# One-hot keys of a graph convolution laid out slot by slot, each written by its own VectorE instruction

## The chip, the core and the metric

The kernel runs on one core of a Trainium2 chip. The metric is the time of one execution on the device, in microseconds (us), as the median of repeated runs. Five engines work side by side on that core: TensorE (PE in the rows; its weight loads are PEld), VectorE (DVE), ScalarE (ACT), GpSimd (POOL) and SyncE (SP, which here issues DMAs). Each engine takes its instructions in order and waits on semaphores.

## The reference

`x` has 1250 rows of 1024 numbers; 40000 edges (`src`, `dst`) connect the rows, sorted by `dst`, whose density falls with its number. Cut to what matters:

```
y   = layernorm(x)
deg = count of dst (+ self loop);  isd = 1/sqrt(deg)
A[d, s] = number of edges s -> d, plus the identity
h   = relu( (isd * A * isd) @ y @ W1 + b1 )          # 1024 -> 1500
x   = x + (isd * A * isd) @ h @ W2 + b2              # 1500 -> 1024
then an FFN layer: layernorm, x @ W.T, a small routed low-rank term, x = x + result
```

The segment sums over edges are done as products with the dense matrix `A`, which the kernel first builds on the chip. The change is in that building.

## The kernel before, in words

**Building A.** The 40000 edges lie in 313 chunks of 128. The nodes are cut into 40 windows of 32 (`W`, line 44). For each window a fixed number of slots is set aside (line 69), 418 in all (`NSLOT`): 54 for the first window, then 24, 19, 16 and so on down to 7 for most of the later ones. A slot is one chunk of 128 edges as far as it touches that window. For each slot TensorE multiplies two one-hot matrices over the 128 edges (line 1427): `src_hot` (128 edges x 128 low bits of the source, the stationary operand) and `key_hot` (128 edges x 320 keys, the moving operand, where a key is the source's tile number times 32 plus the place of `dst` in the window). The products of one window add up in one PSUM bank, of three in turn, and ScalarE copies the bank to `adj` (`take`, line 1061).

**The two one-hots.** `src_hot`: SyncE brings three rows of features per 24 slots with small DMAs (line 440, two buffers), TensorE makes scores of 8 slots (`scores`, line 1377, 8 matmuls of 128 columns, two slot groups ahead), ScalarE applies a relu and writes 8 one-hots at once (`source_hots`, line 1090, a ring of 48 slots). `key_hot`: VectorE writes the keys of 4 slots (`KG`) with one compare (line 659), into a ring of 16 slots (`KRING`, four groups); it waits for TensorE to have used a group (`key_used`) before it writes over it. TensorE waits for `key_made` at every fourth slot. Inside a group the four slots are the innermost dimension, so that the compare has a stride of one and the 320 keys of one slot, which TensorE reads, lie 8 bytes apart.

**What lies beside it.** VectorE takes the layernorm sums of x tiles 5 to 9 between the first 33 key groups (`x_stats`, line 636, at groups 4, 11, 18, 25, 32); ScalarE takes those of tiles 0 to 4 (line 1003), two squares of W1, and `adj`. Once the windows of a tile are done, TensorE sums its degrees and ScalarE copies them out (`degree_out`, line 1046; by lines 120 to 133 tiles 1, 3, 5 and 7 come out at key groups 45, 65, 82 and 96 of 105, that is at slots 180, 260, 328 and 384). GpSimd works in four batches of two tiles (`sources`, line 500): it waits for the degrees of both tiles, computes factors in nine instructions on two columns (`factors`, line 391), scales two tiles of x (`x_val`, line 494, 128x1024 numbers each), and subtracts the high halves of earlier tiles (`source_lo`, line 480): none in the first batch, one in the second, two in the third, three in the fourth. The next stage (T1, line 1502: `A` times the scaled x) starts on TensorE once GpSimd's low halves of tiles 0 to 5 are there. In that stage W1 is read twice through two staging buffers on SyncE's queue, squared and split on ScalarE and VectorE.

**The start.** GpSimd makes constants, among them the table `key_iota` (line 473, 1280 numbers), then clears `feat_rows` (line 477, 6144 numbers) and the rest matrix (line 516, 6400 numbers). VectorE meanwhile cuts the edges' numbers into parts (lines 582 to 620).

The tiles are carved by hand out of four large SBUF arenas, so that `src_hot`, `key_hot` and most others have the name `arena` in the rows; lines tell them apart. A path for other edge counts (`long_path`) isn't taken here.

Of the kernel before, what the change touches and what calls it, by code (L numbers as in the profile page):

```python
# [21 lines left out]
ALU = mybir.AluOpType  # L22
ACT = mybir.ActivationFunctionType
F32 = mybir.dt.float32
# [4 lines left out]
P = 128  # L29
# [29 lines left out]
KG = 4  # L59
# [90 lines left out]
def build(nc, x, src_rows, dst_rows, ranges, line, member, W1, b1, W2, b2, WT, WpdT, bp, simT, temp, WuT, out):  # L150
    with ExitStack() as ctx:
# [53 lines left out]

        c = Carve(arena4, A4)
        src_hot = c.take(SRING * P).rearrange("p (s n) -> p s n", s=SRING)
        key_hot = c.take(KRING * KEYS).rearrange("p (g n s) -> p g n s", s=KG, n=KEYS)
        feat = c.take(3 * CROWS).rearrange("p (j k e) -> p j k e", j=CG, k=3)
        feat_blk = c.take(3 * NBLK * P).rearrange("p (b k e) -> p b k e", b=NBLK, k=3)  # L210
        keys = c.take(2 * CROWS).rearrange("p (h j e) -> p h j e", h=2, j=CG)
        pick_slot = c.take(CG * NSLOT).rearrange("p (j s) -> p j s", j=CG)
        member_sb = c.take(NSLOT + NSLOT % 2 + 2)[:, 0:NSLOT + 1]
        start16, ends16 = c.take(2), c.take(2 * CG).rearrange("p (k j) -> p k j", k=2)
        slot_key = c.take(NG * KG)
        key_iota = c.take(KG * KEYS).rearrange("p (n s) -> p n s", s=KG)
        key_col = c.take(CROWS, F32)
        src_col = c.take(CROWS, F32)
        c = Carve(arena4, A4)
# [238 lines left out]
        def _(gp):  # L458
# [11 lines left out]
                        allow_small_or_imprecise_dtypes=True).then_inc(S_["consts"], 1)  # L470
            for o, v in ((zero16[:], 0.0), (ones16[:], 1.0), (ones[:], 1.0)):
                gp.memset(o, v).then_inc(S_["consts"], 1)
            gp.iota(key_iota, [[1, KEYS], [0, KG]], base=0, channel_multiplier=0,
                    allow_small_or_imprecise_dtypes=True).then_inc(S_["iota_made"], 1)
            gp.wait_ge(S_["cleared"], 6)
            gp.dma_start(b1c, b1).then_inc(S_["b1_in"], 16)
# [94 lines left out]
        def _(dve):  # L571
# [75 lines left out]
            def short_path():  # L647
                link = Link(dve, "link_fast")
                dve.wait_ge(S_["turned"], 1)
                if NG * KG > NSLOT:  # L650
                    V.memset(slot_key[:, NSLOT:], 0.0)
                V.tensor_copy(slot_key[:, 0:NSLOT], bank[4][:, 0:NSLOT]).then_inc(S_["turned_used"], 1)
                dve.wait_ge(S_["turned_used"], 1)
                for g in range(NG):
                    for t in BN_AT.get(g, ()):
                        x_stats(t, link)
                    if g * KG >= KRING:
                        dve.wait_ge(S_["key_used"], g - KRING // KG + 1)
                    V.tensor_tensor(key_hot[:, g % (KRING // KG)], key_iota,  # L659
                                    slot_key[:, KG * g:KG * g + KG].unsqueeze(1).to_broadcast([P, KEYS, KG]),  # L660
                                    ALU.is_equal).then_inc(S_["key_made"], 1)

            def long_path():

                link = Link(dve, "link_slow")
                for i, c in enumerate((key_col, src_col)):
                    dve.wait_ge(S_["turned"], i + 1)
                    V.tensor_copy(c[:, 0:CROWS], bank[4 + i][:, 0:CROWS]).then_inc(S_["turned_used"], 1)
                dve.wait_ge(S_["turned_used"], 2)
                with dve.Fori(0, NWIN) as w:  # L670
                    with dve.Fori(0, NCH) as c:
                        dve.wait_ge(S_["slow_used"], w * NCH + c + 1)
                        V.tensor_scalar(src_hot[:, 0, :], key_iota[:, 0:P, 0], src_col[:, bass.ds(c, 1)], None,
                                        ALU.is_equal)
                        V.tensor_scalar(key_hot[:, 0, :, 0], key_iota[:, :, 0], win_key[:, bass.ds(w, 1)],
                                        key_col[:, bass.ds(c, 1)], ALU.add, ALU.is_equal)\
                            .then_inc(S_["slow_made"], 1)
                for t in range(ACT_STATS, NT):
                    x_stats(t, link)
# [638 lines left out]
        def _(pe):  # L1318
# [48 lines left out]
            with pe.If(bad == 0):  # L1367
# [45 lines left out]
                for w in range(NWIN):  # L1413
                    j = w % WBANKS
                    if w >= WBANKS:
                        pe.wait_ge(S_["adj_made"], w - WBANKS + 1)
                        if w - WBANKS in REST_WINS:
                            pe.wait_ge(S_["rest_made"], w - WBANKS + 1)
                    for n in range(WFIRST[w], WFIRST[w + 1]):
                        if n % KG == 0:  # L1420
                            if n % SG == 0 and n // SG + AHEAD < NSG:
                                scores(n // SG + AHEAD)
                            for g in DEG_AT.get(n // KG, ()):
                                degrees(g, (adj, adj_rest) if g < REST_TILES else (adj,))
                            pe.wait_ge(S_["src_made"], n // SG + 1)
                            pe.wait_ge(S_["key_made"], n // KG + 1)
                        ins = T.matmul(bank[j][:, 0:KEYS], src_hot[:, n % SRING, :],  # L1427
                                       key_hot[:, n % KRING // KG, :, n % KG],
                                       start=(n == WFIRST[w]), stop=False, skip_group_check=True)
                        if n % KG == KG - 1:  # L1430
                            ins.then_inc(S_["key_used"], 1)
                    close_window(j, w % WPT, w // WPT)
                    if w - 1 in REST_WINS:
                        subtract(w - 1, (w - 1) % WBANKS)
# [6 lines left out]
            with pe.Else():  # L1441
                pe.wait_ge(S_["feat_made"], 3)
                pe.wait_ge(S_["keys_ready"], 2)
                pe.wait_ge(S_["slots_picked"], 1)
                for i, parts in enumerate(((keys[:, 0], keys[:, 1]), (feat[:, :, 2],))):
                    for j in range(CG):
                        for h, v in enumerate(parts):
                            ins = T.matmul(bank[4 + i][:, j * P:(j + 1) * P], v[:, j, :], ident16[:],
                                           start=(h == 0), stop=(h == len(parts) - 1))
                    ins.then_inc(S_["turned"], 1)  # L1450
                pe.sem_inc(S_["slow_used"], 1)

                def slow_windows(g):
                    for j in range(WPT):
                        w = WPT * g + j
                        open_window(j)
                        with pe.Fori(0, NCH) as c:
                            pe.wait_ge(S_["slow_made"], w * NCH + c + 1)
                            T.matmul(bank[j][:, 0:KEYS], src_hot[:, 0, :], key_hot[:, 0, :, 0], start=False, stop=True,
                                     skip_group_check=True).then_inc(S_["slow_used"], 1)  # L1460
                        close_window(j, j, g)
                        subtract(w, j)

                slow_windows(0)
                with pe.Fori(1, NT) as g:
                    pe.wait_ge(S_["rest_made"], WPT * g)
                    slow_windows(g)
                for g in range(NT):
                    degrees(g, (adj, adj_rest))
                pe.wait_ge(S_["rest_made"], NWIN)  # L1470
# [276 lines left out]
```

## Time and profile before

| what | value |
|---|---|
| median of 3 runs | 848.22 us (847.72, 850.02, 848.22) |
| profiled execution, first to last instruction | span 847.7 us, 10902 instructions; no other time is given for that execution |
| TensorE busy | 799.1 us (94%), granted clock 0.979 on the mean |
| VectorE, ScalarE, GpSimd busy | 365.7, 334.6, 107.8 us |
| groups of line 1427 (products of the slots) | 129.0 us busy, 418 matmuls |
| groups of line 659 (keys) | 92.7 us busy, 105 instructions, idle 46.3 us before them, nearly all for TensorE |

How to read it: busy time of a group merges what overlaps, while its mean is the time of one instruction from start to end, with the filling of the pipeline. So the step from one instruction to the next is read from a run of several: the length of the run less one mean, by one fewer than their number. "Idle before, releaser" says how long the engine stood still ahead of a group and who ended that.

### The profile page before, as it was taken

What the parts mean: (1) busy time and instruction counts of PE and PEld (TensorE: products, weight loads), DVE (VectorE), ACT (ScalarE), POOL (GpSimd) and SP (SyncE); (2) the same over time, 40 slices, a digit from 0 to 9 for tenths busy, and PEclk for the clock granted to TensorE, in tenths of its full rate; (3) what the DMA queues carried; (4) which work ended last, traced back from release to release, by engine and by line L of the source; (5) the groups of instructions that cost most, each with busy time, mean ns of one, the idle gap of its engine ahead of it and who ended that gap; (6) DMA issues with size and microseconds to landing.
All of it is one profiled execution on the core that took longest, in us unless ns stands there. A gap on an engine that the chain in (4) does not pass through costs nothing.

```text
span 847.7 us, 10902 instructions
## 1 busy us (share of the span) xinstructions
PE 799.1 (94%) x4346; PEld 415.1 (49%) x4346; DVE 365.7 (43%) x709; ACT 334.6 (39%) x639; POOL 107.8 (13%) x113
## 2 busy tenths in 40 slices
PE   2999999989799799999999999999979999989997
PEld 0455555545355455555554444445435567534443
DVE  7776666763336411123431100100675656953221
ACT  1665556526645375565661312411223226300000
POOL 8002342630000000000000000000560010210000
PEclk9999999989899899999999999999989999989999
DMA  8000000033523422212310012200921013011111
GB/s 300 6 4 3 5 21 22 2 157 97 166 75 109 154 66 84 87 56 75 115 60 20 14 63 75 75 13 1 390 65 64 1 51 109 1 50 50 49 50 44
DMA packets 20695, 60.40 MB, mean 71 GB/s; under 512 B 4282, under 2 KB 7139, under 8 KB 20380
## 3 DMA queue, kind: packets, MB, share of 16 engines
q1 hardware_dynamic: 18396, 46.51, 17.1%
q0 software_dynamic: 2240, 13.05, 3.8%
q8 instruction: 44, 0.72, 0.3%
q14 instruction: 15, 0.12, 0.1%
HBM read 50.83 MB, written 8.40 MB: 70 GB/s over the span
## 4 chain that ended last, share of the span: by engine, by line
PE 76%; DVE 10%; ACT 6%; DMA 4%; issue 2%; POOL 1%; SPq 0%; ACTq 0%; DVEq 0%; POOLq 0%
PE psum L1571 18%; PE psum L1548 17%; PE psum L1427 13%; PE psum L1661 10%; PE psum L1599 8%; DMA stage<-in_W 4%; PE psum L1487 3%; PE psum L1390 3%; DVE arena L734 2%; ACT junk L1164 2%; DVE arena L886 1%; ACT arena L1044 1%; ACT arena L1161 1%; ACT junk L1022 1%; PE psum L1591 1%
## 5 line engine op out<-in xcount | busy, mean ns | idle before, releaser
L1548 PE MATMUL psum<-arena 128*128 128x417 f16 (+3 forms) x864 | 156.9, 343 | 4.5 <-DVE arena L755 4.5
L1571 PE MATMUL psum<-arena 128*128 128x512 f16 (+1 forms) x720 | 155.9, 379 | 0.0
L1427 PE MATMUL psum<-arena 128*128 128x320 f16 x418 | 129.0, 459 | 0.1
L1548 PEld LDWEIGHTS psum<-arena 128*128 128x128 f16 (+1 forms) x864 | 86.8, 101 | 73.6 <-DVE arena L755 4.9
L659 DVE TENSOR_TENSOR arena<-arena 128x1280 f16<-128x1280 f16 x105 | 92.7, 897 | 46.3 <-PE psum L1427 46.2
L1571 PEld LDWEIGHTS psum<-arena 128*128 128x128 f16 (+1 forms) x720 | 72.2, 100 | 82.7
L1661 PE MATMUL psum<-arena 128*128 128x512 f16 (+1 forms) x480 | 107.6, 385 | 0.6 <-DVE arena L903 0.6
L1487 PE MATMUL psum<-adj,arena 128*128 128x417 f16 (+2 forms) x480 | 90.4, 350 | 3.3 <-issue 3.3
L1599 PE MATMUL psum<-arena,adj 128*128 128x512 f16 (+3 forms) x400 | 89.9, 385 | 0.0
L1661 PEld LDWEIGHTS psum<-arena 128*128 128x128 f16 (+1 forms) x480 | 48.8, 102 | 57.9 <-issue 3.6
L1487 PEld LDWEIGHTS psum<-adj,arena 128*128 128x128 f16 (+1 forms) x480 | 47.8, 100 | 44.7 <-issue 8.7
L812 DVE TENSOR_TENSOR arena<-val,arena 128x512 f16<-128x512 f32 (+1 forms) x20 | 13.8, 692 | 127.6 <-ACT arena L1242 127.6
L1097 ACT ACTIVATE arena<-psum 128x1024 f16<-128x1024 f32 (+1 forms) x53 | 53.4, 1011 | 35.2 <-PE psum L1390 34.6
L1427 PEld LDWEIGHTS psum<-arena 128*128 128x128 f16 x418 | 42.0, 110 | 47.8 <-issue 47.0
L1599 PEld LDWEIGHTS psum<-arena,adj 128*128 128x128 f16 (+3 forms) x400 | 40.8, 102 | 46.0 <-issue 2.8
L788 DVE TENSOR_TENSOR arena<-val,arena 128x417 f16<-128x417 f32 (+3 forms) x36 | 21.4, 594 | 94.9 <-ACT arena L1202 94.8
L734 DVE SCALAR_TENSOR_TENSOR arena<-stage,small,arena 128x768 f16<-128x768 f32 (+3 forms) x40 | 43.1, 1106 | 40.7 <-ACT arena L1044 40.6
L966 DVE SCALAR_TENSOR_TENSOR arena<-psum,small,arena 128x512 f32<-128x512 f32 (+1 forms) x40 | 27.6, 745 | 65.2 <-PE psum L1661 46.2
L1239 ACT ACTIVATE val<-psum,small 128x512 f32<-128x512 f32 (+1 forms) x20 | 13.6, 679 | 98.3 <-PE psum L1571 96.6
L1044 ACT ACTIVATE arena<-stage,small 128x768 f16<-128x768 f32 (+3 forms) x40 | 35.7, 928 | 26.7 <-DMA stage<-in_W 25.7
L1022 ACT ACTIVATE junk<-stage 128x1024 bf16<-128x1024 f32 (+3 forms) x44 | 37.9, 862 | 19.1 <-DMA stage<-in_W 12.1
L1199 ACT ACTIVATE val<-psum,cols,small 128x417 f32<-128x417 f32 (+3 forms) x36 | 24.8, 688 | 41.4 <-PE psum L1548 32.4
(243 smaller groups left out, 673.1 us busy)
## 6 DMA issues: line engine op xcount, KB each, us to landing
stage<-in_W SPq DMA_DIRECT2D x32, 384.0 KB, 3.2
stage<-in_W SPq DMA_DIRECT2D x22, 512.0 KB, 3.3
arena<-in_x SPq DMA_DIRECT2D x18, 512.0 KB, 10.4
stage<-in_WT SPq DMA_DIRECT2D x12, 512.0 KB, 3.6
out<-arena POOLq DMA_DIRECT2D x9, 512.0 KB, 2.9
adj_rest_dram<-arena POOLq DMA_DIRECT2D x1, 3200.0 KB, 11.4
arena<-adj_rest_dram POOLq DMA_DIRECT2D x1, 3200.0 KB, 14.5
stage<-in_WpdT SPq DMA_DIRECT2D x16, 135.5 KB, 2.3
```

Of the source, the lines that this page charges most:

```text
L659: V.tensor_tensor(key_hot[:, g % (KRING // KG)], key_iota, slot_key[:, KG * g:KG * g + KG].unsqueeze(1).to_broadcast([P, KEYS, KG]), ALU.i ...
L734: V.scalar_tensor_tensor(lo[0:m], src, pw[0:m, p:p + 1], hi[0:m], ALU.mult, ALU.subtract)\
L966: ins = V.scalar_tensor_tensor(o, bank[q + j][0:m, :], scale, x2[0:m, t, j * 512:(j + 1) * 512] if first else o, ALU.mult, ALU.add)
L1022: A(junk[0:m, 0:n], src[0:m, 0:n], ACT.Square, accum_out=ss[0:m, q:q + 1])\
L1044: A(hi[0:m], src, ACT.Copy, scale=pw[0:m, p:p + 1]).then_inc(S_["stage_hi"], 1)
L1097: A(src_hot[:, q:q + n, :].rearrange("p s n -> p (s n)"), score[g % 2][:, 0:n * P], ACT.Relu)\
L1427: ins = T.matmul(bank[j][:, 0:KEYS], src_hot[:, n % SRING, :], key_hot[:, n % KRING // KG, :, n % KG], start=(n == WFIRST[w]), stop=False, ...
L1487: ins = T.matmul(bank[3 * (f % 2) + j][:, 0:n], xp[0:m, t, f * P:(f + 1) * P], adj[0:m, t, n0:n0 + n], start=(t == 0 and p == 0), stop=(la ...
L1548: ins = T.matmul(bank[3 * (mt % 2) + j][0:m, 0:n], w1_slot[mt][:, wp, k, 0:m], t1T[tp][:, k, n0:n0 + n], start=(k == 0 and q == 0), stop=( ...
L1571: ins = T.matmul(bank[2 * (t % 3) + j][0:m, :], hT[hp][0:K, k, t * P:t * P + m], w2_slot[k][0:K, wp, j * 512:(j + 1) * 512], start=(k == 0 ...
L1599: ins = T.matmul(bank[2 * ((t + 1) % 3) + j][0:m, :], a[0:K, s, t * P:t * P + m], z[p][0:K, s, j * 512:(j + 1) * 512], start=(first and p ...
L1661: ins = T.matmul(bank[q0 + j][0:m, :], yp[:, k, t * P:t * P + m], wp[:, k, j * 512:(j + 1) * 512], start=(k == 0 and q == 0), stop=(k == F ...
```

## The change

The keys of one slot become contiguous (`key_hot` has the slot outside and the key inside), the table `key_iota` shrinks from 1280 to 320 numbers, the slots' keys (`slot_key`) are kept as 32-bit numbers, and one compare of two 1280-element tensors per four slots becomes one compare per slot of the table with a number per partition. The last instruction of a group raises `key_made`. A `memset` of two spare columns goes. In the untaken path only the views change.

```diff
-        key_hot = c.take(KRING * KEYS).rearrange("p (g n s) -> p g n s", s=KG, n=KEYS)
+        key_hot = c.take(KRING * KEYS).rearrange("p (g s n) -> p g s n", s=KG, n=KEYS)
...
-        slot_key = c.take(NG * KG)
-        key_iota = c.take(KG * KEYS).rearrange("p (n s) -> p n s", s=KG)
+        slot_key = c.take(NSLOT, F32)
+        key_iota = c.take(KEYS)
...
-            gp.iota(key_iota, [[1, KEYS], [0, KG]], base=0, channel_multiplier=0,
+            gp.iota(key_iota, [[1, KEYS]], base=0, channel_multiplier=0,
...
-                if NG * KG > NSLOT:
-                    V.memset(slot_key[:, NSLOT:], 0.0)
-                V.tensor_copy(slot_key[:, 0:NSLOT], bank[4][:, 0:NSLOT]).then_inc(S_["turned_used"], 1)
+                V.tensor_copy(slot_key, bank[4][:, 0:NSLOT]).then_inc(S_["turned_used"], 1)
...
-                    V.tensor_tensor(key_hot[:, g % (KRING // KG)], key_iota,
-                                    slot_key[:, KG * g:KG * g + KG].unsqueeze(1).to_broadcast([P, KEYS, KG]),
-                                    ALU.is_equal).then_inc(S_["key_made"], 1)
+                    for n in range(KG * g, min(KG * g + KG, NSLOT)):
+                        ins = V.tensor_scalar(key_hot[:, g % (KRING // KG), n % KG, :], key_iota, slot_key[:, n:n + 1],
+                                              None, ALU.is_equal)
+                    ins.then_inc(S_["key_made"], 1)
...
                         ins = T.matmul(bank[j][:, 0:KEYS], src_hot[:, n % SRING, :],
-                                       key_hot[:, n % KRING // KG, :, n % KG],
+                                       key_hot[:, n % KRING // KG, n % KG, :],
                                        start=(n == WFIRST[w]), stop=False, skip_group_check=True)
```

## Rows read from the trace of the kernel before

**Rows 1.** Chain that ended last: start us, us, what; slots' products, then the next stage.

```profile
27.54 2.27 PE psum L1427 x8
30.26 2.27 PE psum L1427 x8
...
170.92 4.19 POOL arena L484 x2
...
176.53 7.57 PE psum L1487 x30
```

**Rows 2.** Group of the keys, 25 to 178 us: busy us, mean ns, idle before and releaser.

```profile
L659 DVE TENSOR_TENSOR arena<-arena 128x1280 f16<-128x1280 f16 x103 | 91.2, 899 | 46.3 <-PE psum L1427 46.2
```

**Rows 3.** Busy us by stretch: PE, PEld, DVE, ACT, POOL (instructions), clock, DMA.

```profile
22.70:90.23 67.53, 66.24 (x433) 34.26 (x432) 46.77 (x74) 43.41 (x68) 4.36 (x7) 1.00 0.02 4
90.23:117.74 27.51, 27.51 (x189) 14.31 (x187) 16.76 (x20) 16.25 (x24) 7.47 (x12) 1.00 0.07 18
117.74:143.16 25.42, 25.42 (x176) 13.19 (x175) 16.81 (x19) 15.99 (x24) 10.50 (x12) 1.00 0.07 19
143.16:163.18 20.02, 19.90 (x142) 10.25 (x141) 15.33 (x15) 12.35 (x19) 12.38 (x13) 1.00 0.01 3
163.18:176.53 13.35, 9.73 (x67) 4.59 (x65) 7.60 (x7) 6.36 (x14) 12.57 (x14) 0.90 0.01 2
```

**Rows 4.** Chain that ended last: matmuls of a later stage that read contiguously.

```profile
452.89 124.37 PE psum L1571 x576
```

**Rows 5.** VectorE: timeline (start us, us of the run) and groups (busy us, mean ns).

```profile
187.73 1.64 DVE L706 TENSOR_SCALAR val<-ident,cols 128x128 f32<-128x128 f32 x8
...
665.28 1.14 DVE L875 TENSOR_SCALAR row_bc<-row_bc,gate 128x256 f32<-128x256 f32 x4
...
L706 DVE TENSOR_SCALAR val<-ident,cols 128x128 f32<-128x128 f32 x10 | 2.1, 271 | 1.6 <-PE psum L1529 1.6
...
L875 DVE TENSOR_SCALAR row_bc<-row_bc,gate 128x256 f32<-128x256 f32 x4 | 1.1, 349 | 0.0
...
13.06 1.76 DVE L614 TENSOR_SCALAR arena<-psum,chunk_row 128x418 f16<-128x418 f32 x3
...
22.71 3.03 DVE L659 TENSOR_TENSOR arena<-arena 128x1280 f16<-128x1280 f16 x4
```

**Rows 6.** VectorE timeline: first and last instruction of one tile's sums.

```profile
25.67 1.28 DVE L641 BATCH_NORM_STATS2 small<-arena 128x6 f32<-128x512 f32 x2
...
27.29 0.14 DVE L645 TENSOR_SCALAR cols<-small 128x1 f32<-128x1 f32 x1
```

**Rows 7.** GpSimd timeline: first instruction of the first and the fourth batch.

```profile
90.23 0.69 POOL L396 TENSOR_SCALAR cols<-cols 128x2 f32<-128x2 f32 x1 [12.90 <-ACT cols L1050]
...
163.18 0.79 POOL L396 TENSOR_SCALAR cols<-cols 128x2 f32<-128x2 f32 x1 [6.87 <-ACT cols L1050]
```

**Rows 8.** GpSimd's scaling of x, line 497: count, ns min/median/max, first and last start.

```profile
L497 POOL TENSOR_SCALAR arena<-arena,cols x8: 1198/1478/2414, 94.9 to 169.2; 128x1024 f32<-128x1024 f32 x8
```

**Rows 9.** GpSimd and VectorE timelines in the third batch.

```profile
151.51 4.80 POOL L484 TENSOR_TENSOR arena<-arena 128x1024 f16<-128x1024 f32 x2
...
151.57 5.43 DVE L659 TENSOR_TENSOR arena<-arena 128x1280 f16<-128x1280 f16 x2 [1.01 <-PE psum L1427]
```

**Rows 10.** GpSimd and VectorE timelines at the start.

```profile
3.62 2.82 POOL L473 IOTA arena<- 128x1280 f16 x1
...
7.09 5.25 POOL L477 MEMSET arena<- 128x6144 f16 x1
12.40 5.53 POOL L516 MEMSET arena<- 128x6400 f32 x1
...
14.75 3.39 DVE L617 TENSOR_SCALAR arena<-arena 128x384 int32<-128x384 int32 x1
```

**Rows 11.** SyncE timeline: the three feature DMAs of 24 slots.

```profile
35.73 2.30 SPq L440 DMA_DIRECT2D arena<-arena  x3
```

**Rows 12.** Chain that ended last, stage T1: a load of W1.

```profile
199.39 4.45 DMA stage<-in_W
```

More of the change, by code:

```diff
@@ L672, in long_path @@
                         dve.wait_ge(S_["slow_used"], w * NCH + c + 1)
-                        V.tensor_scalar(src_hot[:, 0, :], key_iota[:, 0:P, 0], src_col[:, bass.ds(c, 1)], None,
+                        V.tensor_scalar(src_hot[:, 0, :], key_iota[:, 0:P], src_col[:, bass.ds(c, 1)], None,
                                         ALU.is_equal)
-                        V.tensor_scalar(key_hot[:, 0, :, 0], key_iota[:, :, 0], win_key[:, bass.ds(w, 1)],
+                        V.tensor_scalar(key_hot[:, 0, 0, :], key_iota, win_key[:, bass.ds(w, 1)],
                                         key_col[:, bass.ds(c, 1)], ALU.add, ALU.is_equal)\
@@ L1458, in slow_windows @@
                             pe.wait_ge(S_["slow_made"], w * NCH + c + 1)
-                            T.matmul(bank[j][:, 0:KEYS], src_hot[:, 0, :], key_hot[:, 0, :, 0], start=False, stop=True,
+                            T.matmul(bank[j][:, 0:KEYS], src_hot[:, 0, :], key_hot[:, 0, 0, :], start=False, stop=True,
                                      skip_group_check=True).then_inc(S_["slow_used"], 1)
```

## The prediction

> **What bounds the kernel now.** I looked first at the chain of waits: from 27.5 to about 162 us it is a row of the slots' products (line 1427) eight at a time, and it then passes through GpSimd (lines 396 to 484) to the first product of stage T1 at 176.5 [rows 1]. Eight products take 2.27 us, 0.284 each, and the next eight begin 2.72 us after the first [rows 1]; the 0.45 us between are the scores. Then the view by stretch, cut where GpSimd's four batches begin, the first at 90.23 and the fourth at 163.18 [rows 7], which are slots 180, 260, 328 and 384: TensorE is busy nearly all of the first four stretches, VectorE and ScalarE about two thirds [rows 3]. So TensorE sets the time here, and VectorE waits 46 us for it [rows 2]. Elsewhere a matmul that reads contiguously takes 124.37/576 = 0.216 us for 512 columns [rows 4], so 0.135 for 320: the strided one is 2.1 times as dear.
>
> **The change part by part.**
>
> *The matmul.* 418 products fall from 0.284 to 0.135. With the scores eight slots then need 8 x 0.135 + 0.45 = 1.53 us instead of 2.72: TensorE would give up 62 us, and stops being the bound. The rest asks what is late next.
>
> *The key.* One compare per 4 slots (0.76 us, 3.03/4 [rows 5]) becomes four instructions with a number per partition. Two rows have that form on SBUF, in 32 bits: 128 elements at a step of (1.64 - 0.271)/7 = 0.196 us, 256 at (1.14 - 0.349)/3 = 0.264 [rows 5]. That is 0.128 us fixed and 0.53 ns an element. From PSUM the form needs 1.76/3 = 0.59 us or a little less for 418, some 1.0 to 1.1 ns an element behind the same fixed part, so a single SBUF tensor is read at twice that rate; and the old compare, two tensors in 16 bits, runs at 0.59 ns [rows 5], a doubling that comes with 16 bits. A key has both, one SBUF tensor and 16 bits. With both doublings it costs 0.128 + 320 x 0.265 ns = 0.213 us, with one 0.298, with none 0.128 + 320 x 1.03 ns = 0.458. I take 0.213, since either doubling is seen alone and they use different things; the other two are kept as bounds. So VectorE pays 0.85 us per four slots where it paid 0.76: it gets slower, and becomes the bound. The Trainium skill (VectorE: DVE Perf Modes, the section on the TRN2 errata) prices such an instruction at 58 cycles plus a quarter of its elements, 0.144 us at 0.96 GHz by estimate; by it the end would be that of the ScalarE case below, but the fixed part of the rows is dearer, and the rows are used.
>
> *The port.* A VectorE instruction can stand still while GpSimd works: line 617, 384 elements, lasts 3.39 us, until GpSimd's memset is over [rows 10]; two old compares took 5.43 us while GpSimd subtracted two tiles [rows 9]. I take it that a key waits out GpSimd's long instructions, with one key passing between two of them: 1.2 us for a scaling (the least of eight [rows 8]), 2.1 for a subtraction (4.19/2 [rows 1]). The nine small instructions of a batch cost VectorE between nothing and 2.8 us (if each holds up the keys for as long as it lasts, less one key passing each); I take 0.7, near the low end, since the old compares ran through them at their usual length. TensorE has a ring of 16 keys against this, but with VectorE as the bound it is empty.
>
> *The start.* The table takes a quarter of 2.82 us, so GpSimd's two memsets, back to back from 7.09 to 17.93, move 2.1 us ahead [rows 10]. VectorE's casts at 5.05, which now slip in before the first, can then be caught behind it, to about 10.3; line 617 in turn no longer waits its 3 us. Bounds: 2 us gained, 2 lost; I take 1 us lost. The PSUM copy of slot_key writes 32 bits instead of 16, at the same count: nothing, and the memset that goes was 1 element.
>
> *Queues and DMAs.* No DMA is added or moved. SyncE's three feature DMAs need 2.30 us to issue [rows 11], and there are four slot groups between a buffer's release and its next use, 4 x 1.5 to 1.7 us: covered, with some 4 us for landing.
>
> *The sum, stretch by stretch* (VectorE's work, if ScalarE's busy time is less):
> - To slot 180: keys begin at 22.7 + 1; 184 keys x 0.213 = 39.2; five tiles' sums, 1.76 each (25.67 to 27.43 [rows 6]), 8.8. End 71.7. ScalarE, which starts with the first scores some 1.5 us ahead of 27.5 and has 43.4 us of work [rows 3], would end near 69.5. Against 90.2: 18.5 gained.
> - To 260: 80 keys 17.0, two scalings 2.4, small 0.7: 20.1 against 27.5, ScalarE 16.3. 7.4 gained.
> - To 328: 14.5 + 2.4 + 2.1 + 0.7 = 19.7 against 25.4. 5.7 gained.
> - To 384: 11.9 + 2.4 + 4.2 + 0.7 = 19.2 against 20.0. 0.8 gained.
> - The last 13.35 us are GpSimd's own chain (busy 12.57 [rows 3]): unchanged.
>
> Together 32.4 us. Behind it nothing changes: T1's pace comes from W1's loads (4.45 us for one in the chain [rows 12]), whose buffers are freed by squares inside T1, so it moves as a whole. 847.7 - 32.4 = 815.3 us; the median stands 0.5 above the profiled span, so **816**.
>
> **The rivals.**
> *Only one doubling (slower).* At 0.298 a key the stretches are 87.3, 26.9, 25.5 and 24.0: 0.6 us lost in all, and 6.9 with the small instructions at their full 2.8; 849 to 855, say 852. The place is VectorE's key, the price 0.085 us on each; it decides from about 0.30 us a key, where the four stretches add up to the old 163.2. With no doubling, 0.458: stretch one ends at 116.8, and without any port waits the loss is 47 us, 895. Against it: both doublings show in rows of their own; for it: no row shows them together.
>
> *The port costs little, ScalarE bounds.* If keys pass beside GpSimd, the stretches are 71.7, 17.0, 16.0 (ScalarE [rows 3]) and 12.4 (GpSimd's own work): 46 us gained, 802; with some waiting in both directions 804. For it: the small instructions did not lengthen the compares. Against it: 5.43 us for two.
>
> *The port is dearer than I took it.* Small instructions at 2.8 us give back 6 us, and TensorE then stands still for some 2 to 4 us at each subtraction. Its clock was 1.00 in all four stretches and fell to 0.90 in the last, with 3 us idle [rows 3]; at the lower level of 1.2 GHz a slot costs 0.38 us, and some 10 us in that state lose another 2 to 4 us. 825 to 840.
>
> *The stride isn't the cause (no gain).* If the matmul stays at 0.284, TensorE's stretches stay as they are, VectorE's 20.1 and 19.7 hide under them: 849, by the start alone. The Trainium skill (SBUF — State Buffer, Specifications) asks for two hits per 16-byte line for full bandwidth; a step of 8 bytes has them, and by that rule this is the outcome. The trace differs: same weights, same type, 0.284 against 0.135 worked out from contiguous reads [rows 1, 4].
>
> **How the numbers follow.** The forecast (key 0.21, port shared) 0.62; ScalarE bounds 0.17; one doubling or none 0.12; dearer port 0.05; stride not the cause 0.04. The range 801 to 836 takes in the first two and part of the dearer port, and leaves about 0.18 out. A measurement here can tell 0.3% (2.5 us) from no change. Faster: the first two, the dearer port and a little of one doubling, 0.85. Same: most of the stride case and the low end of one doubling, 0.06. Slower: the rest of those, 0.09.
>
> **What would show it.** Right: line 1427's matmuls at a step near 0.136 us; 418 compares at a step near 0.21 when nothing holds them; TensorE waiting for VectorE's key line with VectorE busy nearly throughout from 23 to 140 us; single keys of over 1 us beside lines 497 and 484; GpSimd's batches beginning near 72, 92, 112 and 131, T1 near 144. Wrong: keys at 0.3 or more, or matmuls still at 0.28; ScalarE busy throughout would mean the port is cheap; T1's own length changed would mean the end does not move as a whole.

## The result, and the profile after

The changed kernel takes **811.9 us** (median of four runs, 808.7 to 813.3) where the kernel before takes 848.7 (847.7 to 850.0): a ratio of 0.956 [0.953, 0.958], 36.8 us less. The forecast was 816 with 801 to 836. The execution profiled below has a span of 808.8 us and a time of its own of 811.4.

The page's two groups of the stage, line 1426 being the old 1427 and line 658 the old 659 (columns: busy us, mean ns | idle time ahead of them, and what ended most of it):

```profile
L658 DVE TENSOR_SCALAR arena<-arena 128x320 f16<-128x320 f16 x418 | 102.1, 324 | 0.8 <-PE psum L1426 0.8
...
L1426 PE MATMUL psum<-arena 128*128 128x320 f16 x418 | 74.3, 307 | 14.4 <-DVE arena L658 12.3
```

VectorE waited 46 us for TensorE [rows 2]; now it waits 0.8, and TensorE waits 12.3 for VectorE. The bound has changed sides. By stretch, cut where GpSimd's four batches begin and at T1's first product (columns as in rows 3):

```profile
22.70:72.61 49.91, 43.08 (x444) 30.59 (x443) 49.16 (x217) 42.80 (x68) 4.04 (x7) 1.00 0.02 5
72.61:91.34 18.73, 17.07 (x186) 12.14 (x184) 18.73 (x80) 15.47 (x24) 7.37 (x12) 1.00 0.06 13
91.34:111.98 20.64, 17.17 (x181) 12.65 (x180) 20.64 (x79) 15.59 (x25) 9.46 (x12) 0.92 0.12 36
111.98:130.00 18.02, 13.74 (x135) 9.91 (x133) 17.60 (x55) 11.71 (x19) 11.64 (x14) 0.81 0.02 3
130.00:140.72 10.72, 5.46 (x66) 3.99 (x64) 6.55 (x22) 5.84 (x14) 9.95 (x14) 0.98 0.01 2
```

The third busy time of each row is VectorE's: 49.2 of 49.9 us, then all of 18.7 and 20.6. Against rows 3 the five stretches gave back 17.6, 8.8, 4.8, 2.0 and 2.6 us, 35.8 in all. The chain that ended last says the same in order of time (start us, us, what):

```profile
27.85 0.56 PE psum L1426 x4
...
36.18 5.98 DVE arena L658 x28
...
59.16 65.99 DVE arena L658 x252
...
130.00 0.22 POOL cols L396
...
133.80 2.38 POOL arena L497 x2
136.17 4.18 POOL arena L484 x2
140.35 0.38 issue
140.72 6.99 PE psum L1486 x30
```

Where rows 1 had a row of TensorE's products, there is one of VectorE's keys. 28 keys take 5.98 us, **0.2136 each**; 252 take 65.99, where 53.8 would be 252 x 0.2136. The other 12 us are seen in the timeline (start us, us of the run):

```profile
3.61 0.40 POOL L473 IOTA arena<- 128x320 f16 x1
...
9.98 5.55 POOL L516 MEMSET arena<- 128x6400 f32 x1
...
17.93 0.35 DVE L617 TENSOR_SCALAR arena<-arena 128x384 int32<-128x384 int32 x1
...
29.22 1.25 PE L1426 MATMUL psum<-arena 128*128 128x320 f16 x8
...
60.83 0.21 POOL L491 TENSOR_SCALAR cols<-cols 128x10 f32<-128x10 f32 x1 [45.30 <-ACT junk L1010]
...
75.97 0.37 POOL L398 TENSOR_TENSOR cols<-cols 128x2 f32<-128x2 f32 x1
...
95.90 7.27 DVE L658 TENSOR_SCALAR arena<-arena 128x320 f16<-128x320 f16 x16
...
96.23 3.19 POOL L497 TENSOR_SCALAR arena<-arena,cols 128x1024 f32<-128x1024 f32 x2
...
99.39 2.19 POOL L484 TENSOR_TENSOR arena<-arena 128x1024 f16<-128x1024 f32 x1
```

Sixteen keys beside two scalings and one subtraction last 7.27 us; alone they take 3.5. GpSimd's small instructions (all but the power of line 383, which takes 0.7 us and more by itself) pass in 0.2 to 0.6 us. And eight products last 1.25 us, one on the mean 0.307: a step of (1.25 - 0.307)/7 = 0.135.

Of the 38.9 us between the two profiled spans, 35.8 lie ahead of T1's first product (176.53 to 140.72), 0.9 in T1, and 3.1 far behind, in the last big stage of products (line 1661, now 1660); 0.9 go the other way between. In that last stage, after the same two stops of TensorE (1.5 and 1.33 us, with ten small products between them), the chain of the kernel before shows

```profile
751.24 1.89 PE psum L1674 x4
...
753.12 12.65 PE psum L1661 x48
```

and that of the changed kernel

```profile
715.48 1.04 PE psum L1673 x4
716.51 10.36 PE psum L1660 x48
```

In the profile of before the granted clock had fallen there (0.57 on the mean from 750 to 756 us, so mostly at the lower of its two levels, 1.2 GHz), in the other it had not (1.00 from 714.5 to 720.5). These 3.1 us come or stay away as a whole, and not with the change: of the runs below, the contiguous keys of 384 gain them, and the contiguous keys of 448 do not.

### The profile page after: what moved, and what is told of

It is laid out like the page before. It is cut to its first block, busy times and chain, and to the rows that moved or that the text cites. A ratio compares the mean times of both kernels' runs of the same rounds, so it can differ in the third digit from the quotient of the medians.

```text
span 808.8 us, 11214 instructions
## 1 busy us (share of the span) xinstructions
PE 741.4 (92%) x4346; PEld 406.3 (50%) x4346; DVE 376.7 (47%) x1021; ACT 331.6 (41%) x639; POOL 101.5 (13%) x113
## 4 chain that ended last, share of the span: by engine, by line
PE 63%; DVE 23%; ACT 7%; DMA 4%; issue 2%; POOL 1%; SPq 0%; ACTq 0%; DVEq 0%; POOLq 0%
PE psum L1570 19%; PE psum L1547 18%; DVE arena L658 11%; PE psum L1660 10%; PE psum L1598 9%; DMA stage<-in_W 4%; PE psum L1486 3%; DVE arena L733 2%; ACT junk L1163 2%; DVE arena L885 1%; ACT arena L1043 1%; ACT arena L1160 1%; ACT junk L1021 1%; PE psum L1590 1%; DVE arena L584 1%
## 5 line engine op out<-in xcount | busy, mean ns | idle before, releaser
L658 DVE TENSOR_SCALAR arena<-arena 128x320 f16<-128x320 f16 x418 | 102.1, 324 | 0.8 <-PE psum L1426 0.8
L1426 PE MATMUL psum<-arena 128*128 128x320 f16 x418 | 74.3, 307 | 14.4 <-DVE arena L658 12.3
L1238 ACT ACTIVATE val<-psum,small 128x512 f32<-128x512 f32 (+1 forms) x20 | 13.6, 678 | 98.1 <-PE psum L1570 96.4
L1426 PEld LDWEIGHTS psum<-arena 128*128 128x128 f16 x418 | 35.9, 99 | 33.8 <-issue 17.9
```

The costliest lines, as they stand in the source:

```text
L658: ins = V.tensor_scalar(key_hot[:, g % (KRING // KG), n % KG, :], key_iota, slot_key[:, n:n + 1], None, ALU.is_equal)
```

## The experiments

Each stands against the changed kernel (811.9 us, T1's first product at 140.72). Times are medians; a ratio is to the kernel before, run beside it. The price of a key is read as above, from a row of 28 in the chain.

**1. The layout alone.** Keys contiguous, but one compare of two tensors for four slots, as before.

```diff
-  for n in range(KG * g, min(KG * g + KG, NSLOT)):
-      ins = V.tensor_scalar(key_hot[:, ..., n % KG, :], key_iota, slot_key[:, n:n + 1], None, ALU.is_equal)
-  ins.then_inc(S_["key_made"], 1)
+  V.tensor_tensor(key_hot[:, g % (KRING // KG)], key_iota.unsqueeze(1).to_broadcast([P, KG, KEYS]),
+                  slot_key[:, KG * g:KG * g + KG].unsqueeze(2).to_broadcast([P, KG, KEYS]),
+                  ALU.is_equal).then_inc(S_["key_made"], 1)
```

> The keys stay contiguous, but one VectorE compare of two tensors writes four slots, as in the kernel before (the second tensor is each slot's key, repeated along the 320 keys). The matmul should read at a step of 0.136 us as in the changed kernel, whatever writes the keys. What four keys cost tells the form apart: at the old compare's 0.59 ns an element 0.76 us for 1280 elements, 0.19 us a key, a little less than the 0.213 of the change, and the time would be some 5 to 10 us below the changed kernel's 812. If the doubling of 16 bits goes with the repeated operand (1.03 ns an element, the end without any doubling), 1.38 us for four, 0.35 us a key: the stretch to slot 180 would take 184 x 0.35 + 8.8 = 72 us from 22.9 (to about 95), stage T1 would begin near 190, and the whole would be about 862 us, slower than the kernel before. Theory: the change needs both of its parts, so the second. Rival: the layout alone gives the gain, so the first.

880.0 us, 1.036 [1.034, 1.038]. In its timeline,

```profile
28.91 1.25 PE L1427 MATMUL psum<-arena 128*128 128x320 f16 x8
...
76.83 37.37 POOL L491 TENSOR_SCALAR cols<-cols 128x10 f32<-128x10 f32 x1 [61.29 <-ACT junk L1011]
```

and in its chain

```profile
30.27 9.81 DVE arena L659 x7
```

eight products take the 1.25 us of the changed kernel, and four keys 1.40: 0.35 a key, the end without any doubling. So the gain on the matmul is the layout's, and in this kernel the form of the compare is needed to keep it. But the whole is 18 us above the 862 expected, and the second row shows something that no theory held: a GpSimd instruction on 128 x 10 numbers lasted 37 us.

**2. The form alone.** One compare per slot, keys interleaved by four as before, a step of 8 bytes.

```diff
-  ins = V.tensor_scalar(key_hot[:, g % (KRING // KG), n % KG, :], key_iota, ...
+  ins = V.tensor_scalar(key_hot[:, g % (KRING // KG), :, n % KG], key_iota, ...
```

> One compare with a number per partition for each slot, as in the change, but the keys interleaved four by four as before, so that a compare writes and a matmul reads at a step of 8 bytes. Theory (the matmul's gain comes from the contiguous reads, and one doubling of the key from contiguous writes): the matmul's step is back at 0.284 us, a key costs 0.298 (0.128 + 320 x 0.53 ns) instead of 0.213, and the whole takes 849 to 860 us, not faster than the kernel before (848.7). With no doubling left (0.458 a key) about 895. Rival (the matmul's step was set by something else, or writing at a step costs nothing): a matmul's step of 0.136 or a key at 0.213; if both, 812.

895.2 us, 1.054 [1.053, 1.056]. Timeline, then chain:

```profile
29.94 2.43 PE L1426 MATMUL psum<-arena 128*128 128x320 f16 x8
```

```profile
42.30 10.22 DVE arena L658 x28
```

The products are back at (2.43 - 0.46)/7 = 0.28 (the page's mean of one is 0.459). A key costs 0.36, between the two ends given, not 0.298. Again line 491 stood for 37.7 us, and the first small instruction of the later batches (line 396) for 18.0, 14.7 and 8.8.

**3. A step of 4 bytes.** Slots interleaved by two; the diff is as above with `n % KG // 2, :, n % 2`.

> The keys of two slots are interleaved, so a compare writes and a matmul reads at a step of 4 bytes; the rest is the changed kernel. It shows how the matmul's price goes with the step: 0.136 us at 2 bytes (the change), 0.284 at 8 (before). If any step but 2 costs the double, 0.284 at 4 bytes as well. If the price grows with the bytes passed over, something like 0.19. If only reads that leave a 16-byte line after two elements are slowed, 0.136. A key written at that step: 0.298 if the doubling is lost with any step, 0.213 if not. The whole: with 0.298 and 0.284 as in the run at 8 bytes, 849 to 860; with 0.298 and 0.136 to 0.19 some 845 to 855, VectorE bounding; with 0.213 a key and 0.19 about 812.

870.4 us (one run). Timeline and chain:

```profile
28.93 1.30 PE L1426 MATMUL psum<-arena 128*128 128x320 f16 x8
```

```profile
29.40 8.31 DVE arena L658 x28
```

At 4 bytes the matmul still reads at (1.30 - 0.327)/7 = 0.14 us; the doubling of its time comes between 4 and 8. A key costs 0.297, so one of VectorE's doublings is lost at the smallest step already. The expectation for such a pair was 845 to 855; it is 15 us more, and GpSimd stood 30.8 us at line 491 and 16.2, 12.6 and 6.9 at line 396.

**4. Half of each key.** From the 17th slot on a compare writes 160 of 320 keys, so half of each product isn't computed; the kernel then takes its branch with a second pass over the adjacency (line 1498), so its whole time (958 us) tells nothing of the keys, and only the stage up to T1 is read.

```diff
-  ins = V.tensor_scalar(key_hot[:, g % (KRING // KG), n % KG, :], key_iota, ...
+  q = KEYS if n < KRING else KEYS // 2
+  ins = V.tensor_scalar(key_hot[:, g % (KRING // KG), n % KG, 0:q], key_iota[:, 0:q], ...
```

> From the 17th slot on a compare writes only the first 160 of a slot's 320 keys (the other 160 hold what an earlier slot left, so that half of the product is not computed). Everything else is as in the changed kernel. If VectorE's keys set the time, a key falls from 0.213 to 0.128 + 160 x 0.265 ns = 0.171 us, 0.042 less: 7.7 us of the first stretch, 3.4, 2.9 and 2.4 of the next three, 16.4 together if nothing else is late (795 to 796). ScalarE is next: with its 42.8, 15.5, 15.6 and 11.7 us it would end the first stretch near 69.5 (3 us gained instead of 7.7); then about 802 to 804. If the keys don't set the time (rival: ScalarE or TensorE already does), under 1 us.

A key costs 0.171 (28 in 4.80), as worked out. T1 begins at 128.45, 12.3 us earlier; the stretches are 45.0, 16.2, 16.5, 17.6 and 10.6, so that 4.9, 2.6, 4.2, 0.4 and 0.1 are gained. That is less than VectorE alone would give (16.4) and more than the 8 to 10 with ScalarE behind it: ScalarE is busy 41.9 of 45.0 and 15.2 of 16.2 us, and in the second stretch TensorE is busy for 16.1 of the 16.2. The keys set the time, and ScalarE and TensorE are 3 to 5 us behind.

**5. Short scalings.** GpSimd scales 2 of the 1024 columns of a tile; the rest of x is left unscaled.

```diff
-  gp.tensor_scalar(x_raw[0:m, g, :], x_raw[0:m, g, :], xscale[0:m, g:g + 1], ...
+  gp.tensor_scalar(x_raw[0:m, g, 0:2], x_raw[0:m, g, 0:2], xscale[0:m, g:g + 1], ...
```

> GpSimd's scaling of x works on 2 of the 1024 columns of its eight tiles (the rest of x is left unscaled); nothing else differs from the changed kernel. Theory (a key cannot pass while a long GpSimd instruction runs): the six keys of 1.17 us beside the scalings disappear, about 1.0 us each, so that each of the three stretches that begin with a batch becomes 1.9 to 2.4 us shorter, and the last, which is GpSimd's own chain, 2.4: 8 to 10 us in all, 802 to 804. Rival (keys pass beside GpSimd, and ScalarE or TensorE holds those stretches): only the last stretch moves, 2.4 us, 809.5.

808.2 us, 0.952 [0.949, 0.956], an interval that overlaps the changed kernel's; its four runs lie 6 us apart (804.5 to 810.8), so the stage is what tells:

```profile
71.92:89.15 17.23, 16.62 (x189) 12.45 (x187) 17.23 (x81) 15.24 (x25) 5.66 (x11) 1.00 0.06 12
89.15:106.67 17.52, 15.58 (x177) 11.31 (x175) 17.52 (x73) 15.37 (x25) 7.76 (x13) 1.00 0.15 45
106.67:123.88 17.21, 13.43 (x144) 9.85 (x142) 17.21 (x62) 12.02 (x20) 9.83 (x13) 0.90 0.02 3
```

1.5, 3.1 and 0.8 us less than in the changed kernel, 5.4 where 5.7 to 7.2 were expected for the three. The scalings do hold the keys up. The last stretch gained 0.2 instead of 2.4: its scalings took 0.67 us instead of 2.38, but the small instructions ahead of them 4.3 instead of 3.8, and only the first scaling lies on the way to T1 (see the last stretch, below).

**6. The scaling on VectorE.** Scaling of tiles 0 to 7 and subtraction of tiles 0 to 5 stand in VectorE's stream, and ScalarE's high halves come three key groups later; GpSimd keeps the factors.

```diff
-  glink(factors(gp, glink, *BATCHES[b]))
-  for g in range(*BATCHES[b]):
-      x_val(g)
-  ...
+  factors(gp, glink, *BATCHES[b]).then_inc(S_["fac_made"], 1)
```

> The whole computation, with a part moved: the scaling of tiles 0 to 7 and the subtraction of tiles 0 to 5 go from GpSimd into VectorE's stream of keys, and GpSimd keeps only the small instructions of each batch. If a long GpSimd instruction costs VectorE what it lasts, VectorE loses little by doing the work itself: eight scalings at some 0.67 us for 1.0 to 1.2 of waiting each, six subtractions at about 1.0 us for 2.0 of waiting each (three of the six). Then the stretches to the fourth batch keep their length within 2 us, and the last, 10.7 us of GpSimd's own chain, falls to some 3 to 5: 803 to 806. Rival: VectorE's stream simply becomes 12 us longer, as the work is added to the engine that bounds the stage; the stretches to the fourth batch grow by 6 to 10 us, and the whole is 812 to 820.

816.2 us, 0.961 [0.958, 0.964]: 4 us slower than the changed kernel. The fourth batch began at 127.25, so up to there VectorE gained 2.75 us by doing the work itself, and the rival is out. But T1 began at 144.46:

```profile
136.70 0.40 PE L1371 MATMUL psum<-ones,adj 128*128 128x1 f16 x10 [0.53 <-ACT adj L1075]
144.46 8.12 PE L1497 MATMUL psum<-adj,arena 128*128 128x417 f16 x30 [7.35 <-issue]
```

TensorE stood 7.35 us with no other engine to wait for, while GpSimd's transfer of 3.2 MB, now issued 9 us earlier, was under way (its packets run from 134.69 to 144.31). Near the end of the stop the trace has a transfer of the kind "instruction", 16 KB, from 142.00 to 142.90.

**7. The same, with that transfer after T1's first block.**

```diff
+  gp.wait_ge(S_["t1_mm"], 1)
   gp.dma_start(rest_dram, adj_rest.rearrange("p t d -> p (t d)")).then_inc(S_["spilled"], 16)
```

> The whole computation, as in the run with the scaling on VectorE, with one wait more: GpSimd sends its adj_rest transfer (3.2 MB) only after T1's first feature block. In that run TensorE stood still from 137.1 to 144.5 us with nothing in the profile to wait for, while this transfer ran from 133.9 to 144.3 and one load of instruction code landed at 142.9. Theory: TensorE's code for T1 is loaded behind the transfer, which had been moved up there since GpSimd had less to do. Then T1 begins at 137 to 139 instead of 144.5, its first block ends near 151 (158.6), and the time is 807 to 811 instead of 816. Rival (TensorE waits for something else): T1 still begins near 144.5, and the time stays at 815 to 818.

814.8 us, 0.958 [0.956, 0.961]. T1 begins at 140.90, between the two expectations: half of the stop is gone with the transfer. The 3.6 us that stay are no rest of it: a stop of 3.1 to 3.6 us stands at that place in every run but 6 and 10, and in the kernels before and after it is 3.09 and 3.08. In every one of these profiles a 16 KB transfer of instructions lands in the stop, and T1 begins 1.5 to 1.6 us behind it. It starts 0.65 us after TensorE's last product in the changed kernel (138.29), 1.1 here (138.44) and 4.9 in run 6, where the 3.2 MB are under way; run 10 shows such a delay once more. So this transfer ends the stop, and the large one delays it; that it is TensorE's own code is read from its place, as the profile names no engine for it. Most of the 3.6 us gained on run 6 is lost at once: T1 lasts 103 us (100.4 in run 6, 98.5 in the changed kernel), with the large transfer now beside W1's loads (5.86 us for one in the chain, 4.30 in the changed kernel).

**8. The scaling on ScalarE.** The scaling of tiles 0 to 7 leaves GpSimd's batches and stands ahead of the high half in ScalarE's stream.

```diff
-  for g in range(*BATCHES[b]):
-      x_val(g)
...
+  act.wait_ge(S_["fac_made"], g // 2 + 1)
+  A(x_raw[0:m, g, :], x_raw[0:m, g, :], ACT.Identity, scale=xscale[0:m, g:g + 1],
+    bias=xbias[0:m, g:g + 1]).then_inc(S_["xval_made"], 1)
   act.wait_ge(S_["xval_made"], g + 1)
```

> The whole computation of the changed kernel; the scaling of tiles 0 to 7 goes from GpSimd to ScalarE, which has 3 to 6 us to spare in each of the three stretches that begin with a batch. If it is the long scalings that hold the keys up, the six keys of 1.17 us are gone, each of these stretches becomes 1.9 us shorter (ScalarE then has about 17.6, 17.7 and 13.8 us of work in 16.8 to 18.7), and the whole is 804 to 808. Rival: ScalarE's 2.1 us more in each stretch come where TensorE and VectorE wait for its scores, and nothing is gained: 811 to 814. The 812 of the changed kernel is from other runs than these, so under 3 us is no difference.

810.8 us, 0.954 [0.950, 0.958]: no difference that can be measured. T1 does begin earlier, at 135.53, by 5.2 us:

```profile
91.03:108.82 17.79, 15.38 (x176) 11.51 (x175) 17.77 (x74) 16.77 (x27) 6.39 (x11) 1.00 0.11 30
108.82:124.19 15.37, 12.39 (x136) 9.45 (x134) 15.37 (x54) 13.83 (x22) 8.81 (x11) 0.89 0.02 4
```

Half of it (2.7 us) is given back inside T1, which stops for 1.55 us after eleven products (another 16 KB of instructions come in from 138.39 to 139.27) and lasts 101.2 us instead of 98.5. The rest of the profiled difference is the 3.1 us of clock told of above, which this run did not gain. So ahead of T1 there are some 5 us to be had by taking scalings off GpSimd, and T1 takes half of them.

**9. How long a key may be.** Runs 1 to 3 left the question why GpSimd stands still. Here the kernel is the changed one, but a compare writes 512, 448 or 384 contiguous keys, of which the matmul reads 320 (with 512 and 448 ScalarE's ring has 32 places instead of 48).

```diff
-  key_hot = c.take(KRING * KEYS).rearrange("p (g s n) -> p g s n", s=KG, n=KEYS)
+  key_hot = c.take(KRING * 512).rearrange("p (g s n) -> p g s n", s=KG, n=512)
...
+  key_iota2 = c.take(512)
...
+  ins = V.tensor_scalar(key_hot[:, g % (KRING // KG), n % KG, :], key_iota2, slot_key[:, n:n + 1], ...
```

> Each compare writes 512 contiguous keys of which the matmul reads the first 320 (the rest is never read; ScalarE's ring has 32 places instead of 48 for the room). A key should cost 0.128 + 512 x 0.265 ns = 0.264 us, between the change's 0.213 and the 0.296 of the keys at a step of 4 bytes, but still contiguous. In the runs with keys of 0.296 and 0.358 a GpSimd instruction of 0.2 us stood still for 6.9 to 37 us, while VectorE issued keys without a pause, and with 0.213 it got in after one key. Theory A (it is the step of the writes that keeps GpSimd out, not the length of a key): GpSimd gets in after one key here as well, and the stage is longer by the keys alone, 418 x 0.051 = 20 us less some cover: 826 to 832. Theory B (it is the length of a key): GpSimd stands still for over 5 us in at least two batches, and the time is 845 to 865.

> The same with 448 elements written (0.128 + 448 x 0.265 ns = 0.247 us a key; ScalarE's ring has 32 places for the room). If GpSimd still gets in after one key: 14 us more on VectorE's path than in the changed kernel, 823 to 827. If it is kept out, as with 0.264: GpSimd instructions of 0.2 us that last 5 us and more at two or more of the batches, 840 to 852.

> The changed kernel with keys of 384 elements written and 320 read (0.128 + 384 x 0.265 ns = 0.230 us a key instead of 0.213). If the keys set the time and GpSimd still gets in after one key, 402 keys of the stage cost 0.017 more: 7 us on VectorE's path, 817 to 820. If ScalarE or TensorE already shared the bound, 812 to 815. If a key of 0.230 already keeps GpSimd out (as 0.264 did), a GpSimd instruction of 0.2 us stands still for over 5 us, and the time is 830 to 850.

854.9 us, 1.007 [1.005, 1.009], with 512; 847.4, 1.000 [0.998, 1.001], with 448; 839.3, 0.987 [0.982, 0.992], with 384. In each of them GpSimd is kept out. The timeline of the run with 384, from all its engines:

```profile
60.75 24.89 DVE L659 TENSOR_SCALAR arena<-arena 128x384 f16<-128x384 f16 x108
...
62.37 23.34 POOL L492 TENSOR_SCALAR cols<-cols 128x10 f32<-128x10 f32 x1 [46.79 <-ACT junk L1011]
...
92.15 2.38 POOL L498 TENSOR_SCALAR arena<-arena,cols 128x1024 f32<-128x1024 f32 x2
...
93.38 1.06 ACT L1059 ACTIVATE arena<-arena 128x1024 f16<-128x1024 f32 x1 [13.57 <-POOL arena L498]
...
95.73 0.42 PE L1361 MATMUL psum<-ones,adj 128*128 128x1 f16 x10 [12.81 <-ACT adj L1065]
```

VectorE issues 108 keys without a pause; GpSimd's instruction starts within them and ends 0.1 us after the last. That last key was the last for which the ring had room: TensorE waited for ScalarE, ScalarE for GpSimd's scaling, and GpSimd for VectorE, until VectorE itself had nothing left to do. Then the batch runs through undisturbed, and VectorE goes on 11.6 us later. The later batches repeat it: in runs 2, 3 and 9 each of the twenty GpSimd instructions that stood for over 4 us ended 0.03 to 0.07 us after VectorE's last key ahead of a pause of 6.6 to 11.7 us.

**10. The keys of 512 with a pause.** VectorE waits after every four keys until its own last one is written.

```diff
   ins.then_inc(S_["key_made"], 1)
+  dve.wait_ge(S_["key_made"], g + 1)
```

> The keys of 512 again (0.264 us each), but VectorE waits after every four until its own last one is written, a pause of about 0.1 us. Theory (a GpSimd instruction gets in only when VectorE's stream pauses, and keys of 0.264 us without a pause leave none): every small GpSimd instruction gets in within one group of four, about 1.2 us, instead of standing still for 27, 13.6, 10.8 and 6.4 us; VectorE loses some 10 to 14 us to 105 pauses, and the time is 838 to 852 instead of 855. Rival (the pause has nothing to do with it): the four long waits stay, and the time is 865 to 870.

853.0 us (one run), and GpSimd's timeline has

```profile
70.07 0.24 POOL L492 TENSOR_SCALAR cols<-cols 128x10 f32<-128x10 f32 x1 [54.38 <-ACT junk L1012]
...
86.19 0.39 POOL L397 TENSOR_SCALAR cols<-cols 128x2 f32<-128x2 f32 x1 [12.27 <-ACT cols L1051]
...
110.87 0.23 POOL L397 TENSOR_SCALAR cols<-cols 128x2 f32<-128x2 f32 x1 [18.33 <-ACT cols L1051]
```

The long waits are gone, all four of them, with the same keys. So it is the stream without a pause that keeps GpSimd out. With the pauses four keys take 1.18 us instead of 1.05; even so TensorE's last product ahead of T1 ends 6.9 us earlier than without them (173.93 for 180.78). Of that 4.1 us go at T1's entry, where TensorE stands for 7.67 us instead of 3.54: the 3.2 MB are under way from 170.92, and the 16 KB of instructions (run 7) come only from 179.17 on.

All runs with one number per partition, side by side ("line 491": GpSimd's first small instruction; "line 396": the first of each batch; they are lines 492 and 397 in runs 9 and 10):

| keys written, step | us a key | line 491, us | line 396 in four batches, us | T1 begins | time, us |
|---|---|---|---|---|---|
| 160, 2 B | 0.171 | 0.21 | 0.26, 0.22, 0.33, 0.21 | 128.5 | (other work) |
| 320, 2 B (the change) | 0.214 | 0.21 | 0.40, 0.34, 0.34, 0.21 | 140.7 | 811.9 |
| 384, 2 B | 0.230 | 23.3 | 0.23, 11.2, 9.0, 4.9 | 169.2 | 839.3 |
| 448, 2 B | 0.247 | 25.3 | 0.23, 12.4, 9.5, 5.0 | 177.4 | 847.4 |
| 512, 2 B | 0.263 | 27.2 | 0.23, 13.6, 10.8, 6.4 | 184.3 | 854.9 |
| 512, 2 B, pauses | 0.263 (0.295 with the pause) | 0.24 | 0.39, 0.23, 0.23, 0.23 | 181.6 | 853.0 |
| 320, 4 B | 0.297 | 30.8 | 0.23, 16.2, 12.6, 6.9 | 196.2 | 870.4 |
| 320, 8 B | 0.36 | 37.7 | 0.23, 18.0, 14.7, 8.8 | 223.9 | 895.2 |

The first batch's 0.23 follows straight on line 491, while VectorE stands.

## Why the prediction was right, and where it was not

| step | foretold | measured |
|---|---|---|
| matmul's step | 0.135 us | 0.135 |
| key | 0.213 us | 0.2136 |
| batches begin | 71.7, 91.8, 111.5, 130.7 | 72.6, 91.3, 112.0, 130.0 |
| last stretch | 13.35, unchanged | 10.72 |
| start | 1 us later | keys 0.2 later, products 0.3 |
| stage T1 and after | moves as a whole | T1 0.9 shorter; 3.1 us of clock |

**The matmul.** Right, and shown by runs 1 to 3: 0.135 us with contiguous keys, whatever writes them, and 0.28 at a step of 8 bytes. The Trainium skill (SBUF — State Buffer, Specifications) asks for two hits per 16-byte line, which the 8-byte step has; the runs show half the rate there and the full rate at 4 bytes, so for this operand the measurement decides against that reading.

**The key.** Right in both of its terms. The five lengths from 160 to 512 lie on 0.128 us + 0.265 ns an element within 0.001, the very line that was put together from three other instructions. Both doublings are there only with one tensor and contiguous writes: 0.297 at 4 bytes, 0.35 with two tensors. By the Trainium skill's 58 cycles and a quarter of the elements (VectorE: DVE Perf Modes, the section on the TRN2 errata) the estimate was 0.144; the quarter holds, the fixed part of this form is larger.

**The port.** Right in kind (runs 5 and 8, and the sixteen keys in 7.27 us), a little too dear in size: the 252 keys of the chain hold 12.2 us of stalls where the three batches were put at 13.5 for the long instructions and 2.1 for the small ones. Between the starts of two keys 1.09 us pass beside a scaling and 2.17 beside a subtraction, so a scaling holds a key up by 0.88 us where 1.2 was taken, and a subtraction by 1.96 where 2.1 was. That gain was spent elsewhere: when the four batches begin, VectorE has begun 191, 269, 347 and 401 keys where the sum had 184, 264, 332 and 388, so some 13 keys or 3 us more, and in the fourth stretch TensorE, at a granted clock of 0.81 on the mean, is itself late. That the fourth batch came at 130.0 for 130.7 is partly luck: the four stretches were off by 0.9, -1.4, 0.9 and -1.2 us.

**The last stretch** is the step that failed: "GpSimd's own chain", "unchanged". It became 2.6 us shorter, and GpSimd's subtractions do not end it, although the chain passes through line 484 [rows 1] and the text on the kernel before lets T1 wait for all six low halves. The code waits for one low half per tile, and the sixth ends only after T1 has begun (177.17 and 176.53 before, 142.42 and 140.72 after); in run 10 all are done 11.9 us ahead of T1. What comes ahead of T1 in every run is TensorE's last degree product, then the stop told of in run 7. Before and after (timeline):

```profile
173.04 0.40 PE L1361 MATMUL psum<-ones,adj 128*128 128x1 f16 x10 [0.53 <-ACT adj L1065]
176.53 7.57 PE L1487 MATMUL psum<-adj,arena 128*128 128x417 f16 x30 [3.09 <-issue]
...
135.03 1.06 ACT L1058 ACTIVATE arena<-arena 128x1024 f16<-128x1024 f32 x1 [1.71 <-POOL arena L497]
...
137.24 0.40 PE L1360 MATMUL psum<-ones,adj 128*128 128x1 f16 x10 [2.19 <-ACT adj L1064]
...
140.72 6.99 PE L1486 MATMUL psum<-adj,arena 128*128 128x417 f16 x30 [3.08 <-POOL arena L484]
```

Before, TensorE was busy for 9.73 of the 10.26 us up to the end of that degree product: its slow slot products set this stretch as well. Now it is busy for 5.45 of 7.64, and waits for ScalarE's last copies of `adj`, which stand behind GpSimd's small instructions and first scaling. From the high half that follows this scaling to the end of the degree products it was 4.24 us (169.20 to 173.44) and is 2.61: 1.6 us of the gain. The other 1.0 is the small instructions, 3.8 us for 4.8: three of them lasted 0.66 to 0.79 us beside the old compares of 0.82, and last 0.2 to 0.3 now.

**The start** was put at 1 us lost. GpSimd's table is indeed done after 0.40 us instead of 2.82, and line 617 no longer waits (0.35 us instead of 3.39 [rows 10]), but keys begin at 22.87 instead of 22.71. Within the bounds, mis-sized.

**From stage to time.** 35.8 us ahead of T1 against 32.4 foretold; the median moved by 36.8. The profiled spans differ by 38.9 only because of the clock in the last stage. Of the 4 us that 816 lies above the result, 3.3 are the last stretch and the 0.7 us of the fourth batch.

**The rivals.** That ScalarE would bound is out by a little: it follows 3 to 5 us behind, as TensorE does (run 4). "Only one doubling" was priced at 852. The key of 0.297 (run 3) takes 870. What is missing in the rival's price, and in the bounds of the small instructions too ("between nothing and 2.8 us"), is that the wait can go the other way. The prediction asked only how long GpSimd holds up VectorE; it did not ask whether VectorE, once it is the bound and issues without a pause, leaves GpSimd a turn. With keys 0.016 us longer (run 9, 384) it does not, and 27 of the 37 us are gone, of which the longer keys themselves are at most 418 x 0.016 = 6.7. The prediction came out right on the near side of an edge that it did not see, and that is luck. The Trainium skill (SBUF — State Buffer, the section on the two sides) says that of the two engines the one that starts first has the shared ports for its whole instruction. That alone would make a small GpSimd instruction wait for one key, as it does at 0.214 us; from 0.230 on it waits for 20 to 105, until VectorE has no key left to write.

## What to carry to other kernels

When a change turns an engine from waiting into the bound, ask what its waiting gave to others: in runs 1, 2, 3 and 9 a VectorE that issued without a pause left GpSimd standing. A kernel with GpSimd on the path should have a look at the longest small GpSimd instruction in the trace, since a 0.2 us instruction that lasts 20 is easily read as idle time somewhere else. And price each term from rows of the same form (fixed part and rate apart): that carried the two main terms of this forecast. And where two engines are busy nearly throughout a stretch, ask of each what it would do if the other were faster: the profile's chain names only the one that it met last.

## What the runs showed of the hardware that was not expected

- One-source fp16 compares without a pause let a GpSimd instruction in after one of them at 0.171 and 0.214 us each, and at 0.230 to 0.36 us not before VectorE had nothing left to write, up to 105 of them later. The edge lies between 0.214 and 0.230. A wait of VectorE on its own last result, every four, removes it. Two-tensor compares of 1.40 us kept one GpSimd instruction out for 37.4 us, but let the later ones in after one compare each (1.3 us). Why the edge lies there, and why that form differs, stays open.
- A matmul's moving operand is read at full rate at steps of 2 and 4 bytes (0.135 and 0.14 us for 320 columns) and at half the rate at 8 (0.28).
- A compare's time at a step: 0.214 us contiguous, 0.297 at 4 bytes, 0.36 at 8.
- Executions of one kernel differ along with the granted clock: the six of number 8 lie between 806.0 and 816.1 us, with a mean clock from 0.982 down to 0.972. Where in the kernel they differ, their times alone do not show.
- At the entry of T1 TensorE stands 3.1 to 3.6 us, until a 16 KB transfer of instructions has landed and 1.5 to 1.6 us more have passed; with a 3.2 MB transfer under way it is 7.35 and 7.67 us (runs 6 and 10).
